# Expert loops of a four-layer transformer decoder: rows fetched two tiles ahead into two places, VectorE copying or boosting them, bounds loaded late

**Profiler page.** The page is one execution under the profiler, slowest core; times in us unless marked ns, Lnnn a source line. Parts: engine busy times, 40 slices in busy tenths (PEclk is TensorE's granted clock), DMA queues, the critical chain, the costliest instruction groups (busy, mean ns, idle before and its releaser), DMA issues. The chain is left out here.

```text
span 1453.2 us, 31042 instructions
## 1 busy us (share of the span) xinstructions
PE 1283.3 (88%) x10024; PEld 1038.6 (71%) x10024; DVE 819.5 (56%) x2684; ACT 472.5 (33%) x1119; POOL 482.6 (33%) x461
## 2 busy tenths in 40 slices
PE   5898799997899988798999899997899998899995
PEld 4676688985566656687888677775556665699995
DVE  5798334436677766232454447654557767455553
ACT  3556011113565552011111224443355564111110
POOL 1244622222224534224112345732322532422222
PEclk9999899998999999999999789997999999999998
DMA  9001333322102202743442400000100101645533
GB/s 307 28 27 36 132 118 124 98 67 68 42 23 85 98 24 88 227 153 110 133 148 86 127 8 9 1 1 1 30 16 16 60 24 39 223 99 134 135 52 87
DMA packets 85603, 119.38 MB, mean 82 GB/s; under 512 B 11184, under 2 KB 63152, under 8 KB 85200
## 3 DMA queue, kind: packets, MB, share of 16 engines
q1 hardware_dynamic: 45408, 50.86, 11.4%
q10 hardware_dynamic: 25856, 35.14, 7.8%
q0 software_dynamic: 14224, 31.92, 7.6%
HBM read 81.86 MB, written 38.13 MB: 83 GB/s over the span
## 5 line engine op out<-in xcount | busy, mean ns | idle before, releaser
L1333 PEld LDWEIGHTS bank<-f_xT,f_up 128*128 128x128 f32 x2144 | 258.9, 194 | 8.3 <-DVE f_xT L1205 3.0
L1333 PE MATMUL bank<-f_xT,f_up 128*128 128x128 f32 x2144 | 260.0, 277 | 2.1 <-DVE f_xT L1205 2.1
L415 DVE TENSOR_REDUCE mha_nmax<-bank 128x2 f32<-128x512 f32 x256 | 170.0, 686 | 109.6 <-PE bank L559 82.7
L1342 PE MATMUL bank<-f_down,f_hT 128*128 128x256 f32 x832 | 200.1, 384 | 0.3 <-DVE f_hT L1239 0.3
L308 ACT ACTIVATE l_took<-bank 128x512 f32<-128x512 f32 x256 | 138.9, 598 | 142.6 <-PE bank L567 142.6
L559 PE MATMUL bank<-l_took,mha_q 32*128 32x256 f32 x1024 | 146.3, 403 | 40.9 <-DVE mha_nmax L415 29.1
L1342 PEld LDWEIGHTS bank<-f_down,f_hT 128*128 128x128 f32 x832 | 151.7, 192 | 18.1 <-issue 0.5
L1096 POOL DMA_INDIRECT yout<-f_y,f_to x66 | 81.2, 1230 | 245.9 <-DVE f_y L1282 113.0
L1143 ACT ACTIVATE f_hT<-bank,f_b 128x128 f32<-128x128 f32 x148 | 46.2, 363 | 316.0 <-PE bank L1333 316.0
L559 PEld LDWEIGHTS bank<-l_took,mha_q 32*128 32x128 f32 x1024 | 89.3, 185 | 80.6 <-DVE mha_nmax L415 54.1
L567 PE MATMUL bank<-l_took 32*128 32x256 f32 x1024 | 143.2, 401 | 0.7 <-ACT l_took L308 0.7
(11 more groups left out here) (292 smaller groups left out, 2331.9 us busy)
## 6 DMA issues: line engine op xcount, KB each, us to landing
f_up<-in_W ACTq DMA_DIRECT2D x26, 512.0 KB, 4.8
f_xt<-rows SPq DMA_DIRECT2D x88, 132.0 KB, 2.1
f_down<-in_W ACTq DMA_DIRECT2D x20, 512.0 KB, 5.6
f_xt<-rows SPq DMA_DIRECT2D x20, 264.0 KB, 2.7
ring<-yout SPq DMA_DIRECT2D x8, 512.0 KB, 4.0
mha_ctxT<-in_ctxT SPq DMA_DIRECT2D x16, 256.0 KB, 3.0
f_up<-in_W SPq DMA_DIRECT2D x6, 512.0 KB, 6.5
f_up<-in_V ACTq DMA_DIRECT2D x6, 512.0 KB, 4.1
```

The lines of the kernel that those rows point to most:

```text
L415: vector.tensor_reduce(nmax[:, p, :, at], ps_s[n % 2][:, :].rearrange("p (k s) -> p k s", s=S), AX.X, ALU.min).then_inc(max_ready, 1)
L1333: ins = pe.matmul(into, up[q][i][:, c, m * P:(m + 1) * P], xT[:, c, :], start=c == 0, stop=c == DC - 1)
L1342: ins = pe.matmul(ps_y[:, 0:D], hT[:, m, :], down[q][:, m, :], start=m == 0, stop=m == HC - 1)
```

**Starting point.**

| | us |
|---|---|
| median of 3 runs | 1455.81 |
| lowest, highest | 1451.76, 1464.73 |
| the profiled execution | 1454.83 |
| its span | 1453.2 |
| TensorE busy | 1283.3 (88%) |
| VectorE busy | 819.5 (56%) |
| ScalarE, GpSimd busy | 472.5, 482.6 (33% each) |

**Task.**

```python
x = x + L0_xattn(norm(x), ...);  x = x + L0_ffn(norm(x), ...)    # experts, joint lists
x = x + L1_xattn(norm(x), ...);  x = x + L1_ffn(norm(x), ...)    # experts, two passes
x = x + L2_xattn(norm(x), ...);  x = x + L2_ffn(norm(x), ...)    # mLSTM, then a gated mix
x = x + L3_xattn(norm(x), ...);  x = x + L3_ffn(norm(x), ...)    # experts, gated, capacity

# L0 expert:  h = relu(xs @ W1[e] + b1[e]);  ye = h @ W2[e] + b2[e]
# L1, for i in (0, 1): eo = expert(boost, chosen[i]);  boost = boost + 0.5 * eo
#     out = layer_norm(x + p0 * eo0 + p1 * eo1) * gamma + beta
# L3 expert:  a = xin @ W[e];  b = xin @ V[e];  y = a * (b * sigmoid(b)) @ W_out[e]
```

**Modification.** Expert loops (all three expert layers):

- `xt` is now a tile of 128 x 256 that VectorE writes. The DMA lands in `stage`, two slots in the space of `took`, which the attention has left (`slot(j)` is slot j mod 2). SyncE fetches tile j as soon as tile j - 1 has landed and VectorE has emptied the slot, so up to two tiles ahead.
- VectorE's `staged(j + 2)` runs behind `xT_of(j + 1)`: it copies the row into `xt`, in the second pass it computes row + 0.5 * eo into it; then come `marks` and, in the second pass, `base` (now 4 places, also in `took`).
- TensorE turns with 2 transposes in both passes, and waits for `staged` where it waited for the DMA.
- The upper bound of an expert is loaded just before its loop, on SyncE, ScalarE and VectorE. TensorE still loads all eight ahead, with one `keep_busy` matmul behind each; the block ahead of the first pass shrinks from 22 to 6, the one ahead of the second from 24 to 8.
- SyncE waits for the scatter (in the second pass for the first one's stores) behind two loads of bounds, and only once.

Third layer: the gamma product and the addition of the first three batches move from GpSimd to VectorE (two `scalar_tensor_tensor` a tile: `z_centre` beside GpSimd's root, then `z_in`), as do `finish` of the last batch and the last `f_add`. The TensorE filler at its start goes from 20 to 12 plus 4, and 11 and 5 filler matmuls are new around the last batch's turning.

```diff
-            ends = ends_of(sync, p)
-            if p:
-                all_stored(sync, passes[0], count)
-            else:
-                sync.wait_ge(rt.scattered, rt.all_scattered)
             def tiles(e, lo, hi):
+                rows = rows_of(sync, p, e)
                 sync.wait_ge(rt.padded[p][e], 16)
-                rows = rows_of(sync, p, e) if e else first
+                if e == 0:
+                    if p:
+                        all_stored(sync, passes[0], count)
+                    else:
+                        sync.wait_ge(rt.scattered, rt.all_scattered)
                 with sync.Fori(lo, hi) as j:
-                    sync.wait_ge(at.xT_ready, PRIMED + j)
-                    sync.dma_start(xt[:, 0:width[p]], rows(j)).then_inc(at.x_landed, 16)
+                    fetch(p, at, j, rows(j))
...
+        def fetch(p, at, j, rows):
+            sync.wait_ge(at.x_landed, PRIMED + 16 * j)
+            sync.sem_inc(went_on, 1)
+            sync.wait_ge(at.based if p else at.marked, PRIMED + j)
+            sync.sem_inc(went_on, 1)
+            sync.dma_start(slot(j)[:, 0:width[p]], rows).then_inc(at.x_landed, 16)
...
+            def staged(j):
                 vector.wait_ge(at.x_landed, PRIMED + 16 * j + 16)
-                vector.tensor_copy(marks[...], xt[:, TOK:TOK + 4]).then_inc(at.marked, 1)
+                row = slot(j)
                 if p:
-                    based(j)
+                    vector.scalar_tensor_tensor(out=xt[:, :], in0=row[:, ROW:ROW + D], scalar=0.5, in1=row[:, 0:D],
+                                                op0=ALU.mult, op1=ALU.add).then_inc(at.staged, 1)
+                else:
+                    vector.tensor_copy(xt[:, :], row[:, 0:D]).then_inc(at.staged, 1)
+                vector.tensor_copy(marks[...], row[:, TOK:TOK + 4]).then_inc(at.marked, 1)
+                if p:
+                    ...  # base, as before, into 4 places
...
-                        if p:
-                            marked(j + 1)
                         vector.wait_ge(at.h_done, PRIMED + UPS * j + 2)
...
-                    if not p:
-                        marked(j + 1)
                     xT_of(j + 1)
+                    staged(j + 2)
...
-        keep_busy(pe, G, PS[7], 22)
+        keep_busy(pe, G, PS[7], 6)
...
-            ends = ends_of(pe, p)
+            ends = []
+            for e in range(E):
+                ends.append(end_of(pe, p, e))
+                keep_busy(pe, G, PS[7], 1)
...
-                    if p:
-                        pe.matmul(to, xt[:, c * P:(c + 1) * P], G.const("ident"), start=True, stop=False)
-                        ins = pe.matmul(to, xt[:, ROW + c * P:ROW + (c + 1) * P], half[:, :], start=False, stop=True)
-                    else:
-                        ins = pe.transpose(to, xt[:, c * P:(c + 1) * P], G.const("ident"))
+                    ins = pe.transpose(ps_t[:, c * R:(c + 1) * R], xt[:, c * P:(c + 1) * P], G.const("ident"))
...
-                keep_busy(pe, G, PS[7], 24)
+                keep_busy(pe, G, PS[7], 8)
...
+            def z_centre(b):   # VectorE, third layer
+                vector.wait_ge(gamma_in, 16)
+                for i in range(TPB):
+                    ... (fused - mean) * gamma
+            def z_in(b):
+                vector.wait_ge(z_root, b + 1)
+                for i in range(TPB):
+                    ... X + fused * rstd
+            def finish(b): ...   # gain, then X + h, on VectorE
+            def f_add(b): ...
...
-            keep_busy(pe, G, ps_s[0], 20)
+            keep_busy(pe, G, ps_s[0], 12)
             centre(0)
+            centre(1)
+            keep_busy(pe, G, ps_s[0], 4)
             turn_x(0)
...
+                if w_ == B:
+                    keep_busy(pe, G, ps_x, 11)
                 if w_ >= LAG:
                     turn_f(w_ - LAG)
+                if w_ == B:
+                    keep_busy(pe, G, ps_o[0], 5)
```

More of the change, by code:

```diff
@@ L996, in moe_block, with slot, end_of, each_expert @@
     zeroed = sem("zeroed")
-    def ends_of(eng, p):
-        return [eng.value_load(rt.bounds[0:1, p, 0, e:e + 1], min_val=0, max_val=TILES) for e in range(E)]
-    def each_expert(ends, body):
+    def slot(j):
+        return stage[:, bass.ds(j % 2, 1), :].rearrange("p o w -> p (o w)")
+    def end_of(eng, p, e):
+        return eng.value_load(rt.bounds[0:1, p, 0, e:e + 1], min_val=0, max_val=TILES)
+    def each_expert(end, body):
+        lo = 0
         for e in range(E):
-            body(e, ends[e - 1] if e else 0, ends[e])
-        return ends[-1]
+            hi = end(e)
+            body(e, lo, hi)
+            lo = hi
+        return lo
     def rows_of(eng, p, e):
@@ L1123, in scalar_program @@
                 prime(act, at.hT_ready[0])
-            ends = ends_of(act, p)
             def expert(e, lo, hi):
@@ L1145, in expert @@
                         ins.then_inc(at.hT_ready[0], 1)
-            count = each_expert(ends, expert)
+            count = each_expert(lambda e: end_of(act, p, e), expert)
         if SUMMED:
@@ L1179, in vector_program @@
             shares(vector.memset(y[:, :, D:ROW], 0.0))
-            shares(vector.tensor_scalar(half[:, :], G.const("ident"), 0.5, None, ALU.mult))
         if leaving:
@@ L1282, in expert @@
                         vector.tensor_tensor(out_to(y), ps_y[:, 0:D], b2[:, e, :], ALU.add).then_inc(at.y_ready, 1)
-            count = each_expert(ends, expert)
+            count = each_expert(lambda e: end_of(vector, p, e), expert)
             vector.wait_ge(at.y_ready, PRIMED + count)
@@ L1343, in expert @@
                     ins.then_inc(at.y_done, 1)
-            each_expert(ends, expert)
+            each_expert(lambda e: ends[e], expert)
         if not SUMMED:
@@ L2287, in _ @@
                     scale(w_)
+                if w_ == B - 1:
+                    finish(w_)
                 if more:
@@ L2291, in _ @@
                     outputs(w_ - LAG)
+            f_add(B - 1)
+            vector.wait_ge(f_added, B)
         @block.tensor
```

101 lines of the change are left out of this document (60 added, 41 removed).

**Outcome.** The kernel now needs 2.4% less time.

| | before | after |
|---|---|---|
| median, us | 1457.95 (4 runs) | 1422.03 (4 runs) |
| lowest, highest | 1451.76, 1464.73 | 1419.55, 1424.73 |
| the profiled execution | 1454.83 | 1419.55 |
| its span | 1453.2 | 1417.8 |

The ratio is 0.9758, 95% interval 0.9726 to 0.979. The forecast was 1417, with a range from 1399 to 1436. Run again later (6 runs, median 1420.13), the changed kernel stood at 0.9762, 0.9721 to 0.9803.

A forecast was written before the change was run, and what follows sets the result against it. It took TensorE as the bound in the expert loops (floor 3.73 us a tile), plus waits for the rows' DMA. Terms summed to 38.1 saved from 1454.8: 1416.7, on the median 1417.7, forecast 1417, range 1399 to 1436.

The forecast's parts named there:

- First layer: First layer's expert loop: 5.4 us saved from boundary waits for rows and 0.5 at the start, sum 5.9.
- Second layer, first pass: Second layer's first pass: fetching two tiles ahead saves 7.1 us, plus 0.9 in its first tile: 8.
- Between the passes: Second layer, between its passes: earlier fetch moves the turning from 696.28 to 688.2, 8 us saved.
- boost 0.5 (the nearest row is `base`): Between the passes: VectorE's first row + 0.5 * eo takes 0.5 us, priced by `base`, same form, 0.51.
- Second pass: Second layer's second pass: VectorE sets it at 4.1 us a tile, plus 4.3 for seven bound loads; 12 us saved.
- The sign that I had named for VectorE as the bound: Second pass: VectorE's result operation starting more than 0.4 us behind the next tile's first matmul shows VectorE as the bound.
- Rival 1: Second pass: VectorE is not the bound, its queue absorbs the extra work; pass takes 72, total 1404 us; chance 0.2.
- Rival 2: Expert loops: the rows' DMA stays late, half the waits stay, second pass at 4.4 a tile; 1430 us; chance 0.15.
- Fourth layer: Fourth layer: late second tile saved (about 1.3 us), but TensorE starts at the lower clock (3.1): net 1.8 lost.
- Third layer: Third layer: 4 us saved at its start and 2 at its end.
- Rival 3: Thinner fillers leave TensorE at 1.2 GHz at the second pass (3.4 us) and third layer's start (3): 1423; chance 0.15.
- Rival 4: Both passes of the second layer and the first layer: VectorE and GpSimd block each other; 1517 us, slower; chance 0.03.

The follow-up runs named there:

- e3_beta: Changed kernel with GpSimd's eight additions of beta moved from between the second layer's passes to ahead of its first loop; 1419.78 us.
- e7_thrice: Changed kernel with VectorE computing the second pass's boost (row + 0.5 * eo) two more times a tile into a spare tile; 1420.1 us.
- e6_small: Changed kernel with each weights' transfer of the second pass cut from 0.5 MB to 4 KB, experts computing with old weights; 1414.31 us.
- e11_fillers: Changed kernel with more TensorE fillers: 8 ahead of each first pass instead of none, 15 instead of 8 ahead of the second; 1415.99 us.
- e2_wait: Changed kernel with ScalarE issuing a first pass's first weights' DMAs only once the first two tiles of rows have landed; 1410.68 us.
- e8_l2: Changed kernel with the third layer put back word for word as in the kernel before; 1423.99 us.
- after_again: The changed kernel itself, run and profiled again on the same chip as the follow-up kernels; 1420.13 us.
- e10_best: Changed kernel plus four edits: beta added earlier, third expert's weights earlier (layers one, two), fourth layer's first weights held back, SyncE's second-pass bounds loaded ahead; 1405.3 us.
- e4_four: Changed kernel with the second pass's boost undone: VectorE copies both row halves, TensorE adds them by four matmuls; 1431.58 us.
- e5_third: Changed kernel with the third expert's weights loaded at the start of each layer with the first two; 1418.99 us.

**Why the prediction was right, and where not.**

The total held (1417 forecast, 1422.03 measured, inside the range), by terms that erred in both directions.

- **First layer**, 5.9 forecast. From the bounds to the end of the loop 151.8 before, 146.8 after: 4.9. The loop gave 5.7, as its term had it. The 0.5 for the start had the wrong sign: 0.8 lost (the first matmul slid back by 1.6), though 0.8 alone is less than starts of equal code scatter.
- **Second layer, first pass**, 8 forecast, 6.7 measured (100.6 to 93.9). The loop gave 6.4 of 7.1. The 0.9 for the first tile was seen right as an effect (9.49 became 5.89), but the first matmul slid back by 3.3, and 0.3 was left.
- **Between the passes**, 8 forecast, 5.8 measured at the first matmul. The step that failed is "boost 0.5 (the nearest row is `base`)". It took 3.27, and e3_beta shows GpSimd's additions as the reason. I had priced the boost by a row with only a scatter beside it, though the 2.69 in the earlier trace rows was the nearer case. The term for the fetch was right: 6.7 behind the end of the pass was forecast, and 6.75 measured.
- **Second pass**, 12 forecast, 14.7 measured (17.8 in the second profile). The step that failed is "VectorE, not TensorE, sets this pass: I take 4.1". The mean of the 17 periods, 4.12, met the figure by chance. Undisturbed tiles take 3.73 to 3.86, e7_thrice finds 0.6 of slack, and e6_small puts all of the excess on the weights: with them away each of the 17 periods is 3.73, though the third operation and the loads of bounds are there. So the 4.1 a tile was too high by some 0.3, and the 4.3 for seven loads was nothing. That the way back and the new waits, added to the cycle, overlap with other work is likely, but not shown. The sign that I had named for VectorE as the bound was ill chosen (see below). Rival 1 had the mechanism, and its 72 fell short by what the weights cost: in e6_small the whole pass takes 72.7 (683.88 to 756.53). Rival 2 had part of the rest: rows stay late at boundaries, seen through VectorE.
- **Fourth layer**, 1.8 lost forecast, 4.9 lost measured (178.0 to 182.9 from the bounds). The cold start was right: 6.18 for the first 32 matmuls where about 7 was forecast, and e11_fillers and e2_wait bring 3.84 back. The first tile as a whole lost 0.9 (7.09 to 7.96). The other 3.9 are the first matmul, which slid from 10.3 behind the bounds to 14.2. That step was left out of the sum: ScalarE's late bounds put its weights ahead of the rows. e2_wait, with the late bounds kept and the weights held back, has it at 9.8.
- **Third layer**, 6 forecast for both ends, 5.1 by e8_l2. Against the kernel before, from the end of the second pass, the first turning came 1.9 earlier and the first spread of the layer (L2410) 3.3 earlier, 4.1 against e8_l2; the forecast had 4. At the end some 1.4 came before the last output, and L2455 took 1.99 instead of 3.63. "`f_add` on VectorE saves 0.6" gave nothing: from the output to the next block it is 3.2 us either way, and ScalarE and VectorE wait there for TensorE's sequencer in both kernels (3.1 and 1.8 to 2.6 us).
- **Rival 3** (the clock) was half there: the second pass did start at less than full speed (granted clock 0.69 in its first tile, 1.00 in the same tile before), 5.47 for the tile, cured with 3.84 by e11_fillers. The third layer's start did not get slower: from its first turned context to its first spread (775.04 to 793.61; 810.38 to 828.80 before) the granted clock is 0.83, 0.80 before. **Rival 4** (blocking by GpSimd) showed its price, but only for one operation: GpSimd's scatters beside the copies cost nothing that the rows show (0.28 to 0.29 a copy).

The sign for VectorE as the bound was that its result operation starts more than 0.4 behind the next tile's first matmul. In an undisturbed tile of the changed kernel:

```profile
693.70 1.95 PE L1342 MATMUL bank<-f_xT,f_up 128*128 128x128 f32 x16
693.90 0.42 DVE L1286 TENSOR_TENSOR f_y<-bank,f_b 128x256 f32<-128x256 f32 x1 [0.15 <-PE bank L1351]
694.67 0.48 DVE L1289 SCALAR_TENSOR_TENSOR f_z<-f_y,f_marks,l_took 128x256 f32 x1 [0.35 <-DVE f_y L1286]
```

The result (L1289) starts 0.97 behind, so the sign fires. But it fires in the kernel before as well: the result at 744.31 is 0.90 behind TensorE's first matmul at 743.41, and there VectorE had stood 0.86 for TensorE. The sign tells nothing. What tells is that VectorE waits for TensorE ahead of the sum (0.15), and that e7_thrice's extra 0.75 hardly shows.

The Trainium skill, Trainium Architecture — The Big Picture, What this means for kernel authors, calls the port pair that VectorE and GpSimd share an exclusive lock, not a split of bandwidth. These rows agree as far as they go: beside additions of 1.25 each even a copy of 128x4 took 1.23 us. The boost of 3.27 was held for longer than one addition; it ended at 679.62, 0.28 behind the last of them. The Trainium skill, Perfetto Trace Analysis, Roofline, gives the 16 DMA engines of one core about 435 GB/s in all. Here the stretch from the weights' issue to the rows in the fourth layer's start (1221.69 to 1231.19) shows a DMA share of 0.87 and a mean of 269 GB/s; the high share agrees with engines that are nearly full, and the rate is not reached there.

**What to carry to other kernels.**

When waits move off one engine, list every DMA whose issue becomes earlier with them: 1.5 MB that were harmless behind the critical fetch cost about 4 us in front of it here, and moving them to just ahead of that fetch's own source was no better. Price an operation that is new on an engine by the row with the same neighbours, not by the row with the same shape, and ask what it will stand beside once it comes earlier. And a floor lowered by x a tile yields x only where nothing is late just underneath: undo each half of a change alone to see which one paid. Check a sign before you rely on it: if the kernel before already shows it, it says nothing about the change.

**What was not expected of the hardware.**

- GpSimd additions of 128x512 (1.25 us each) held VectorE operations on SBUF, even a tiny one: 0.16 became 1.23 (128x4), 0.29 became 1.42, about one addition each, and 0.43 became 3.27, more than two. Beside indirect DMAs issued by GpSimd nothing of the kind is seen: the copies into `f_xt` have a median of 0.28, and `base` took 0.51.
- A rows' load of 132 KB was used 2.15 us after its issue with no weights under way, 6.4 with 1.5 MB of weights issued 3.1 us ahead of it on another queue, 6.9 with 1 MB issued 1.5 us ahead.
- In the fourth layer TensorE ran its next 32 matmuls in 3.84 us after 1.88, 1.26 or 0.75 us of idle, and in 6.18 after 5.35. A short idle is no promise: in e11_fillers' second layer 1.19 us ahead of the first turning (with 0.80 and 0.76 shortly before) were followed by a granted clock of 0.69.
- Profiles of equal code differ by steps. From the third layer's last output to the fourth layer's bounds it is 244.5 us in seven of them (after, after_again and e2_wait among them), 247.7 in e11_fillers, 249.1 in e10_best and 251.4 to 252.0 in e4_four, e5_third and e7_thrice, though none of these kernels touches what runs there. In the third layer three of them are 3 to 6 us shorter than the rest. What makes the steps stays open. They are one reason why single runs of a kernel here differ by up to 1%, and why a stage of a single profile tells 2 us at best.
